# Two layers of attention: the first pass of scores over four heads at once, in quarters of the array's rows

## The chip, the cores and the metric

The kernel runs on one core of a Trainium2 chip. Its time is the device time of one execution in microseconds, the median of three runs. Below, PE is the matmul engine (TensorE), PEld its weight loads, DVE is VectorE, ACT is ScalarE, POOL is GpSimd, SP is SyncE, which issues the DMAs.

## The reference

There are 16 samples. `x` and `ctx` are 256 x 512 each, in fp32. The mask is all ones.

```
# layer 0 (a non-local block; C = 256 channels, CI = 128, N = 512)
g, phi  = g_w @ ctx + g_b,  phi_w @ ctx + phi_b            # 128 x 512
theta   = theta_w @ x + theta_b                            # 128 x 512
y       = (theta^T phi / 512) g^T                          # computed as theta^T (phi g^T)
x1      = batchnorm(w_w @ y^T + w_b) + x                   # 256 x 512
# layer 1 (cross attention, 16 heads of 32)
a       = layernorm(ctx) * gamma + beta
Q, K, V = x1 @ Wq^T,  a @ Wk^T,  a @ Wv^T
attn    = softmax(mask(Q_h K_h^T / sqrt(32)))              # 256 x 256 for each head h
out     = x1 + tanh(gate) * (concat_h(attn V_h) @ Wo^T)
```

## The kernel before, in words

**Numbers in two parts.** Most products are done in a one-pass fp32 format of less precision (F32R). So each operand is cut into a high part and a low part (the rest), and `product` adds three passes: high x high, high x low, low x high. ACT writes the high parts out of PSUM, DVE or POOL the low parts. Attention itself (`attend`) uses plain fp32 matmuls, each of which shows as two in the trace, on strips of 32 columns of the array, one for each of four heads.

**Scores are computed twice.** The softmax subtracts each query's maximum. The first pass, `scores(n)` (line 1042), computes the scores of one head with queries on the partitions, and DVE takes the row maxima, negated, into `nmx` (line 809). PE transposes eight heads' maxima (`maxima_transposed`, line 1056), DVE writes them in a high and a low part to `mrow` (lines 816 and 818), and DMAs put them into rows 97 and 98 of `qst`. The second pass, `scores_t(k)` (line 1079), computes the transposed scores, with the maxima subtracted by two more rows of the product, and ACT takes the exponential (line 515).

**The stack.** A head has only 32 rows of Q and K. For both passes the parts are stacked: `kst` holds K high in rows 0 to 31, again in 32 to 63, K low in 64 to 95, the mask in row 96; `qst` holds Q high, Q low, Q high again and ones. One matmul over 97 rows then gives the three passes and the mask. The stack is built for every sample in two halves of eight heads: ACT moves the high parts (line 541), SP's DMAs bring the low parts (line 255) and copy the high ones (line 262). All of a half count on one semaphore, `half_in`. The unstacked parts lie in `ks` and `qs`, four groups of four heads, each head on its own 32 partitions; `qs` shares its memory with `gp` (the parts of phi and g).

**Turns.** All engines run a program `turn(cb, nb, pb)`, 14 of them in a loop: sample cb attends, nb (the next) projects, pb (the one after) is prepared. On PE a turn is: 16 `scores_t` of cb with nb's products laid between (M = phi g^T at line 975, A from M, w_y, K tiles, x1's transposes, Q tiles) and three `attend`; then V products, the last `attend`, and 16 `scores` of nb. Between these lie the other V products (line 916, tile C), O products (tile E), the transposes of the maxima, and pb's phi and g, layer-norm transposes (line 925) and theta. The order is written out by hand. Waits are on semaphores, and an engine does its instructions in order, so what stands behind a waiting one waits too.

**Banks of the first pass.** PSUM has eight banks. `scores(n)` writes D0, D1, ST0, ST1 in rotation for n below 10 and then ST0 and ST1 alone, since D0 and D1 are wanted for pb's transposes. From n = 4 on it waits for the maximum that frees its bank, while the maxima of the other banks go on. Its other waits are `half_in` (the stack, at n = 0 and n = 8), `QL_done` (Q's low part written) and the exponentials of the last two heads of cb.

Of the kernel before, what the change touches and what calls it, by code (L numbers as in the profile page):

```python
# [12 lines left out]
P = 128  # L13
# [22 lines left out]
def two_layer_cross_attention(  # L36
# [19 lines left out]
    with ExitStack() as ctx:  # L56
# [42 lines left out]
        ones = sb("ones", [P, DH])  # L99
        neg_half = sb("neg_half", [P, 2])  # L100
# [5 lines left out]
        mask_row = sb("mask_row", [B, C], F32R)  # L106
# [48 lines left out]
        SB = [(DB + ST)[n % 4] if n < 10 else ST[n % 2] for n in range(H)]  # L155
# [29 lines left out]
        q_moved = [sem(f"q_moved{i}", 4) for i in range(2)]  # L185
        mrow_in, stored = sem("mrow_in", 64), sem("stored", 16)
# [51 lines left out]
        def _(sp):  # L238
# [38 lines left out]

            def load_weight(n):
                for k0, k1, place in stage[n]:
                    sp.dma_start(place, big[n][1][k0 * P:k1 * P, :].rearrange("(k p) n -> p k n", p=P)  # L280
                                 ).then_inc(stage_in[n][0], 16)
# [26 lines left out]
            def turn(cb, nb, pb):  # L308
                if pb is not None and cb is not None:
                    load_c(pb)  # L310
                if nb is not None:
                    stack_k(nb, 0)
                    if cb is None:
                        stack_k(nb, 1)
# [36 lines left out]
        def _(pool):  # L351
            pool.memset(ident[:, :], 0.0).then_inc(ident_set[0], 1)
            pool.memset(ones[:, :], 1.0).then_inc(const_done[0], 1)
# [267 lines left out]
        def _(dve):  # L621
# [35 lines left out]
            def phi_g_cast(s, i):  # L657
                after(dve, pg32_done, s, i + 1)
# [74 lines left out]
            def turn(cb, nb, pb):  # L733
# [73 lines left out]
                def maximum(n):  # L807
                    after(dve, pre_full, nb, n + 1)
                    dve.tensor_reduce(nmx[:, :, n], SB[n][:, :].rearrange("p (a s) -> p a s", a=2),  # L809
# [58 lines left out]
                if projects:  # L868
                    for n in range(10):
                        maximum(n)  # L870
                if attends:
                    final(0)
                if projects:
                    maximum(10)
                    maxima_rows(0)
                    maximum(11)
                    maximum(12)
                if pb is not None:
                    phi_g_high(pb, 0)
                if projects:  # L880
                    maximum(13)
                if pb is not None:
                    phi_g_high(pb, 1)
                if projects:
                    maximum(14)
                    maximum(15)
# [20 lines left out]
        def _(pe):  # L907
# [11 lines left out]
            def a_transposed(s_, nb):  # L919
                after(pe, xhat_done, s_, 2)  # L920
                for d in range(KN):
                    if d % 2 == 0 and nb is not None:
                        after(pe, max_done, nb, 9 + d // 2)
# [43 lines left out]
            def turn(cb, nb, pb):  # L967
# [96 lines left out]
                def scores_t(k):  # L1064
# [3 lines left out]
                    if k == 0 and is_first(cb):  # L1068
                        pe.wait_ge(stack_set[0], 16)
                    if k % 8 == 0:  # L1070
                        after(pe, mrow_in, cb, 32 * (k // 8 + 1))
# [85 lines left out]
                for k in range(H):  # L1157
# [48 lines left out]
                V_AT = {0: (4, 6), 1: (6, 10), 2: (10, 13), 3: (13, 17), 4: (17, 19), 5: (19, 21), 6: (21, 24)}  # L1206
                for n in range(H if projects else 0):
                    scores(n)
# [73 lines left out]
```

## Time and profile before

| | |
|---|---|
| median of 3 runs | 772.71 us (772.44 to 773.89) |
| the profiled execution | 771.48 us |
| its span, first to last instruction | 769.6 us |
| PE busy | 752.9 us, 98%, 6024 matmuls |
| DVE busy | 587.5 us, 76% |
| ACT busy | 517.6 us, 67% |
| POOL busy | 355.6 us, 46% |
| granted clock of TensorE, mean | 0.995 |

Engine names are as above. "L12" is line 12 of the kernel. A tile is named as out<-in with buffer numbers left out: D<-kst,qst is a matmul into bank D0 or D1 from the stack. Matmuls are pipelined and their ends are modelled, so a busy PE isn't PE at its peak, and a matmul's duration is longer than the distance to the next one. The chain of waits is followed back from the last instruction to what released each step.

### The profile page before, as it was taken

What the parts mean: (1) busy time and instruction counts of PE and PEld (TensorE: products, weight loads), DVE (VectorE), ACT (ScalarE), POOL (GpSimd) and SP (SyncE); (2) the same over time, 40 slices, a digit from 0 to 9 for tenths busy, and PEclk for the clock granted to TensorE, in tenths of its full rate; (3) what the DMA queues carried; (4) which work ended last, traced back from release to release, by engine and by line L of the source; (5) the groups of instructions that cost most, each with busy time, mean ns of one, the idle gap of its engine ahead of it and who ended that gap; (6) DMA issues with size and microseconds to landing.
All of it is one profiled execution on the core that took longest, in us unless ns stands there. A gap on an engine that the chain in (4) does not pass through costs nothing.

```text
span 769.6 us, 17826 instructions
## 1 busy us (share of the span) xinstructions
PE 752.9 (98%) x6024; PEld 642.4 (83%) x6024; DVE 587.5 (76%) x1016; ACT 517.6 (67%) x870; POOL 355.6 (46%) x363
## 2 busy tenths in 40 slices
PE   6988999999999999999999999999999999999998
PEld 6877888888889888888888889888888888889875
DVE  7667777867878687777968778787787968787686
ACT  5576867667585766867667585776758677586733
POOL 4354455445445453455455445553444545445501
PEclk9999999999999999999999999999999999999999
DMA  8341513224141332413224142322513134150221
GB/s 272 93 114 41 127 57 87 54 69 123 56 110 49 94 79 69 123 56 89 49 74 118 56 123 61 85 63 69 123 56 96 43 88 105 63 130 30 58 56 56
DMA packets 33686, 64.73 MB, mean 84 GB/s; under 512 B 7410, under 2 KB 9090, under 8 KB 31618
## 3 DMA queue, kind: packets, MB, share of 16 engines
q1 hardware_dynamic: 33666, 64.46, 30.8%
q8 instruction: 12, 0.20, 0.1%
q14 instruction: 8, 0.07, 0.0%
HBM read 21.90 MB, written 8.40 MB: 39 GB/s over the span
## 4 chain that ended last, share of the span: by engine, by line
PE 91%; DVE 3%; DMA 2%; ACT 1%; SPq 1%; issue 1%; ACTq 0%; DVEq 0%
PE D L916 23%; PE C L916 22%; PE E L916 11%; PE ST L1079 8%; PE PV L1103 8%; PE ST L1042 5%; PE PV L1113 3%; PE D L1042 3%; PE PV L975 2%; PE C L1000 2%; PE D L925 2%; DMA qst<-qst 1%; SPq L255 1%; PE PV L1056 1%; ACT kst L541 1%
## 5 line engine op out<-in xcount | busy, mean ns | idle before, releaser
L420 POOL TENSOR_TENSOR pts<-pt 128x256 f32<-128x256 f32 x240 | 174.9, 742 | 216.8 <-ACT pt L515 142.6
L515 ACT ACTIVATE pt<-ST 128x512 f32<-128x512 f32 x248 | 138.9, 587 | 106.4 <-PE ST L1079 106.4
L753 DVE RECIPROCAL rec<-PV 128x256 f32<-128x256 f32 x62 | 109.0, 1758 | 26.1 <-PE PV L1113 22.2
L809 DVE TENSOR_REDUCE nmx<-ST 128x2 f32<-128x512 f32 x160 | 106.7, 683 | 11.6 <-PE ST L1042 10.4
L916 PE MATMUL C<-wv,cs 128*128 128x512 f32 x384 | 109.3, 396 | 0.0
L916 PE MATMUL D<-cs,wk 128*128 128x256 f32 x768 | 101.1, 281 | 0.0
L916 PE MATMUL D<-xs,wq 128*128 128x256 f32 x768 | 100.7, 281 | 0.0
L916 PE MATMUL E<-wo,os_ 128*128 128x512 f32 x360 | 99.7, 399 | 0.1
L1079 PE MATMUL ST<-qst,kst 99*128 99x256 f32 x496 | 96.5, 292 | 0.0
L916 PEld LDWEIGHTS D<-cs,wk 128*128 128x128 f32 x768 | 95.0, 188 | 0.2
L916 PEld LDWEIGHTS D<-xs,wq 128*128 128x128 f32 x768 | 94.9, 188 | 0.0
L1079 PEld LDWEIGHTS ST<-qst,kst 99*128 99x128 f32 x496 | 75.2, 190 | 16.2 <-ACT pt L515 7.0
L541 ACT ACTIVATE qst<-gp 32x512 fp32r<-32x512 f32 x128 | 80.7, 630 | 4.1
L541 ACT ACTIVATE kst<-ks 32x512 fp32r<-32x512 f32 x128 | 80.4, 628 | 2.7
L809 DVE TENSOR_REDUCE nmx<-D 128x2 f32<-128x512 f32 x96 | 63.2, 688 | 13.0 <-PE D L1042 13.0
L916 PEld LDWEIGHTS E<-wo,os_ 128*128 128x128 f32 x360 | 62.4, 189 | 9.8 <-DVE res L829 0.4
L916 PEld LDWEIGHTS C<-wv,cs 128*128 128x128 f32 x384 | 64.4, 189 | 6.3
L1042 PE MATMUL ST<-kst,qst 97*128 97x256 f32 x320 | 67.0, 293 | 0.2
L1103 PE MATMUL PV<-pt,vt 128*32 128x256 f32 x992 | 66.4, 385 | 0.0
L399 POOL TENSOR_TENSOR os_<-a,os_ 128x512 fp32r<-128x512 f32 x30 | 38.9, 1297 | 57.1 <-DVE os_ L769 57.1
L1042 PEld LDWEIGHTS ST<-kst,qst 97*128 97x128 f32 x320 | 56.0, 191 | 9.8 <-DVE nmx L809 1.1
L736 DVE TENSOR_TENSOR ks<-D,ks 128x512 fp32r<-128x512 f32 x32 | 22.1, 692 | 50.1 <-ACT ks L526 50.1
(123 smaller groups left out, 1219.2 us busy)
## 6 DMA issues: line engine op xcount, KB each, us to landing
cin<-ctx SPq DMA_DIRECT2D x16, 512.0 KB, 3.7
xin<-x SPq DMA_DIRECT2D x16, 512.0 KB, 4.5
kst<-ks SPq DMA_DIRECT2D x128, 64.0 KB
kst<-kst SPq DMA_DIRECT2D x32, 256.0 KB
qst<-gp SPq DMA_DIRECT2D x128, 64.0 KB
qst<-qst SPq DMA_DIRECT2D x32, 256.0 KB
out<-res SPq DMA_DIRECT2D x15, 512.0 KB, 3.0
pt<-wkT SPq DMA_DIRECT2D x1, 1024.0 KB, 8.0
```

The source lines that it names most:

```text
L399: pool.tensor_tensor(os_[:, 1, 2 * i:2 * i + 2, :], o32[:, 2 * i:2 * i + 2, :], os_[:, 0, 2 * i:2 * i + 2, :].bitcast(F32), ALU.subtract). ...
L420: pool.tensor_tensor(pts[:, k % 4, :], pt[:, k % 8, 0:C], pt[:, k % 8, C:2 * C], ALU.add).then_inc(pts_done[0], 1)
L515: act.activation(pt[:, k % 8, :], TB[k % len(TB)][:, :], ACT.Exp, scale=SCALE).then_inc(exp_done[0], 1)
L541: act.activation(dst[0:DH, n:n + 2, :], src[DH * j:DH * j + DH, 0, 2 * half:2 * half + 2, :].bitcast(F32), ACT.Copy).then_inc(moved[half][ ...
L736: dve.tensor_tensor(dst, bank_[:, :].rearrange("p (a t) -> p a t", a=2), hi.bitcast(F32), ALU.subtract).then_inc(done[0], 1)
L753: dve.reciprocal(rec[:, :], src[:, C:2 * C]).then_inc(rec_done[0], 1)
L809: dve.tensor_reduce(nmx[:, :, n], SB[n][:, :].rearrange("p (a s) -> p a s", a=2), AX.X, ALU.max, negate=True).then_inc(max_done[0], 1)
L916: last = pe.matmul(dst, left(a, k), right(b, k), start=(n == 0), stop=(n == len(jobs) - 1))
L1042: last = pe.matmul(SB[n][:, t * C:(t + 1) * C], qst[0:R_MASK + 1, n, t * P:(t + 1) * P], kst[0:R_MASK + 1, n, :], start=True, stop=True)
L1079: last = pe.matmul(TB[k % len(TB)][:, s * C:(s + 1) * C], kst[0:R_ALL, n, s * P:(s + 1) * P], qst[0:R_ALL, n, :], start=True, stop=True)
L1103: pe.matmul(dst[DH * j:DH * j + DH, 0:C], vt[:, s, DH * h:DH * h + DH], pt[:, (g % 2) * 4 + j, s * C:(s + 1) * C], start=(s == 0), stop=(s ...
L1113: last = pe.matmul(dst[DH * j:DH * j + DH, C:2 * C], ones[:, :], pts[:, j, :], start=True, stop=True)
```

## The change

The first pass no longer reads the stack. `scores(q)`, now four calls instead of sixteen, computes heads 4q to 4q + 3. Each head's 32 rows of `qs` and `ks` lie on their own 32 partitions and so in their own 32 rows of the array, and each head writes its own bank (D0, D1, ST0, ST1). For each half of the queries there are four matmuls that add the mask (one row of ones times a mask row, laid on partitions 0, 32, 64 and 96 by four new DMAs a sample) and then three passes of four matmuls over 32 rows.

With it come: other waits of `scores`; the wait for the stack before the second pass and, on DVE, before the rounding of phi and g, as `gp` is the memory from which the stack is filled; another order of DVE's maxima; V and O products in four blocks between the four `scores`, the next sample's phi, g, transposes and theta behind them; and in the first half of the turn K tiles 0 and 1 at k = 1, M at k = 2 (was 1), A at k = 4 (was 3).

```diff
-        SB = [(DB + ST)[n % 4] if n < 10 else ST[n % 2] for n in range(H)]
+        SB = DB + ST
...
+            def load_mask(s):
+                after_plain(sp, pre_full, s, 0)
+                if is_first(s):
+                    sp.wait_ge(bias_stored[0], 16)
+                for j in range(4):
+                    sp.dma_start(mask_rows[DH * j:DH * j + 1, :].bitcast(F32),
+                                 mask_bias[s].rearrange("(o n) -> o n", o=1)).then_inc(mask_in[0], 16)
...
             def phi_g_cast(s, i):
+                for h in range(2):
+                    after(dve, half_in[h], s, 0)
...
                 if projects:
-                    for n in range(10):
+                    for n in range(8):
+                        maximum(n)
+                    maxima_rows(0)
+                    for n in range(8, 12):
                         maximum(n)
                 if attends:
                     final(0)
                 if projects:
-                    maximum(10)
-                    maxima_rows(0)
-                    maximum(11)
-                    maximum(12)
+                    for n in range(12, 16):
+                        maximum(n)
                 if pb is not None:
                     phi_g_high(pb, 0)
...
-                def scores(n):
-                    if n == 0:
-                        if is_first(nb):
-                            pe.wait_ge(qst_set[0], 16)
-                    if n % 8 == 0:
-                        after(pe, half_in[n // 8], nb, HALF_IN)
-                    if n < 2:
-                        after(pe, QL_done, nb, n + 1)
-                    elif n >= 4:
-                        after(pe, max_done, nb, n - 3 if n < 12 else n - 1)
-                    elif cb is not None:
-                        after(pe, exp_done, cb, 13 + n)
+                def scores(q):
+                    if q == 0:
+                        after(pe, QL_done, nb, 2)
+                        after(pe, mask_in, nb, 64)
+                        if cb is not None:
+                            after(pe, exp_done, cb, H)
+                    else:
+                        after(pe, max_done, nb, 4 * q)
                     for t in range(2):
-                        last = pe.matmul(SB[n][:, t * C:(t + 1) * C], qst[0:R_MASK + 1, n, t * P:(t + 1) * P],
-                                         kst[0:R_MASK + 1, n, :], start=True, stop=True)
-                    last.then_inc(pre_full[0], 1)
+                        rows = slice(t * P, (t + 1) * P)
+                        for j in range(4):
+                            pe.matmul(SB[j][:, t * C:(t + 1) * C], one_row[DH * j:DH * j + 1, :],
+                                      mask_rows[DH * j:DH * j + 1, :], start=True, stop=False)
+                        for a, b in PASSES:
+                            for j in range(4):
+                                head = slice(DH * j, DH * j + DH)
+                                last = pe.matmul(SB[j][:, t * C:(t + 1) * C], qs[head, a, q, rows], ks[head, b, q, :],
+                                                 start=False, stop=((a, b) == PASSES[-1]))
+                                if t == 1 and (a, b) == PASSES[-1]:
+                                    last.then_inc(pre_full[0], 1)
...
                     if k % 8 == 0:
+                        after(pe, half_in[k // 8], cb, HALF_IN)
                         after(pe, mrow_in, cb, 32 * (k // 8 + 1))
...
                         if k == 1:
+                            k_tile(0)
+                            k_tile(1)
+                        if k == 2:
                             m_product()
-                            k_tile(0)
-                        if k == 3:
+                        if k == 4:
                             a_product()
-                            k_tile(1)
...
+                if projects:
+                    scores(0)
+                    if attends:
+                        v_matmuls(4, 14)
+                    scores(1)
+                    if attends:
+                        v_matmuls(14, 24)
+                        o_matmuls(0, 3)
+                    scores(2)
+                    maxima_transposed(0)
+                    if attends:
+                        o_matmuls(3, 12)
+                    scores(3)
+                if pb is not None:
+                    phi_g(pb, 0, nb)
+                    phi_g(pb, 1, nb)
+                    a_transposed(pb, nb)
+                    theta(pb)
```

## Rows read from the trace of the kernel before

**Rows 1.** Part 1 of the page: engine, busy us (share of the span), instructions.

```profile
PE 752.9 (98%) x6024; PEld 642.4 (83%) x6024; DVE 587.5 (76%) x1016; ACT 517.6 (67%) x870; POOL 355.6 (46%) x363
```

**Rows 2.** Part 4 of the page: the chain that ended last, by engine.

```profile
PE 91%; DVE 3%; DMA 2%; ACT 1%; SPq 1%; issue 1%; ACTq 0%; DVEq 0%
```

**Rows 3.** The list of waits: who waited for whom, us in total, times, longest.

```profile
PEld D L1042 <- DMA qst<-qst: 4.1, 6, 2.1
```

**Rows 4.** PE in order of time: start, us, instruction, operands, count.

```profile
338.53 0.64 PE L1079 MATMUL ST<-qst,kst 99*128 99x256 f32 x4
...
705.30 0.64 PE L1079 MATMUL ST<-qst,kst 99*128 99x256 f32 x4
```

**Rows 5.** Groups of line 1042: operands, count | busy us, mean ns | idle before.

```profile
L1042 PE MATMUL ST<-kst,qst 97*128 97x256 f32 x320 | 67.0, 293 | 0.2
...
L1042 PE MATMUL D<-kst,qst 97*128 97x256 f32 x192 | 40.4, 294 | 2.6 <-DMA qst<-qst 2.3
...
L1042 PEld LDWEIGHTS D<-kst,qst 97*128 97x128 f32 x192 | 34.3, 189 | 17.0 <-issue 4.9 <-DMA qst<-qst 4.1 <-DVE nmx L809 1.4
```

**Rows 6.** The chain in order of time, 300 to 350: start, us, piece.

```profile
318.84 0.43 PE D L1042 x2
...
319.73 0.24 PE D L1042 x2
...
322.08 0.93 PE C L916 x4
...
331.25 1.43 PE C L916 x12
...
332.92 0.88 PE D L925 x8
...
334.03 1.39 PE C L916 x6
...
335.66 1.41 PE E L916 x6
337.07 0.22 PE PV L1056 x2
...
339.16 0.96 PE PV L975 x8
```

**Rows 7.** Weight loads in windows of 0.06 us (317.30, 317.33) and at 318.7.

```profile
317.33 0.13 PEld L1103 LDWEIGHTS PV<-pt,vt 128*32 128x32 f32 x4 [0.36 <-issue]
...
317.33 0.16 PEld L1103 LDWEIGHTS PV<-pt,vt 128*32 128x32 f32 x8 [0.36 <-issue]
...
318.76 0.30 PEld L1042 LDWEIGHTS D<-kst,qst 97*128 97x128 f32 x2 [0.41 <-issue]
```

**Rows 8.** DVE in order of time, 316 to 341, in the first pass.

```profile
321.57 1.28 DVE L809 TENSOR_REDUCE nmx<-D 128x2 f32<-128x512 f32 x2
322.77 1.28 DVE L809 TENSOR_REDUCE nmx<-ST 128x2 f32<-128x512 f32 x2
...
330.19 0.40 DVE L816 CAST mrow<-PV 8x256 fp32r<-8x256 f32 x1
...
330.97 1.27 DVE L809 TENSOR_REDUCE nmx<-ST 128x2 f32<-128x512 f32 x2
```

**Rows 9.** DVE in order of time, between the products M and A.

```profile
340.16 0.29 DVE L774 TENSOR_SCALAR m<-PV 128x128 f32<-128x128 f32 x1 [0.48 <-PE PV L975]
...
341.27 0.29 DVE L781 TENSOR_TENSOR ms<-m,ms 128x128 fp32r<-128x128 f32 x1
```

**Rows 10.** PE in order of time, the first sample's scores and what follows.

```profile
45.27 0.64 PE L1042 MATMUL D<-kst,qst 97*128 97x256 f32 x4
...
61.24 0.71 PE L1079 MATMUL ST<-qst,kst 99*128 99x256 f32 x4
```

**Rows 11.** Stretches: from, to, length, busy of PE, PEld, DVE, ACT, POOL; granted clock.

```profile
48.70:52.20 3.50, 1.59 (x11) 1.49 (x11) 2.88 (x6) 3.50 (x5) 2.15 (x2) 0.91 0.18 40
52.20:55.60 3.40, 3.40 (x21) 3.40 (x19) 2.49 (x6) 1.15 (x2) 3.40 (x2) 0.59 0.03 7
```

More of the change, by code:

```diff
@@ L99, in two_layer_cross_attention @@
         ones = sb("ones", [P, DH])
+        one_row = sb("one_row", [P, P], F32R)
         neg_half = sb("neg_half", [P, 2])
@@ L105, in two_layer_cross_attention @@
         mask8 = sb("mask8", [B, C], U8)
-        mask_row = sb("mask_row", [B, C], F32R)
+        mask_rows = sb("mask_rows", [P, C], F32R)
+        mask_row = mask_rows[0:B, :]
         no_key = sb("no_key", [B, 1])
@@ L185, in two_layer_cross_attention @@
         q_moved = [sem(f"q_moved{i}", 4) for i in range(2)]
+        mask_in = sem("mask_in", 64)
         mrow_in, stored = sem("mrow_in", 64), sem("stored", 16)
@@ L312, in turn @@
                     stack_k(nb, 0)
+                    load_mask(nb)
                     if cb is None:
@@ L352, in _ @@
             pool.memset(ident[:, :], 0.0).then_inc(ident_set[0], 1)
+            pool.memset(one_row[:, :].bitcast(F32), 1.0)
             pool.memset(ones[:, :], 1.0).then_inc(const_done[0], 1)
@@ L808, in maximum @@
                     after(dve, pre_full, nb, n + 1)
-                    dve.tensor_reduce(nmx[:, :, n], SB[n][:, :].rearrange("p (a s) -> p a s", a=2),
+                    dve.tensor_reduce(nmx[:, :, STN[n]], SB[n % 4][:, :].rearrange("p (a s) -> p a s", a=2),
                                       AX.X, ALU.max, negate=True).then_inc(max_done[0], 1)
@@ L873, in turn @@
                 if projects:
-                    maximum(10)
-                    maxima_rows(0)
-                    maximum(11)
-                    maximum(12)
+                    for n in range(12, 16):
+                        maximum(n)
                 if pb is not None:
                     phi_g_high(pb, 0)
-                if projects:
-                    maximum(13)
-                if pb is not None:
                     phi_g_high(pb, 1)
-                if projects:
-                    maximum(14)
-                    maximum(15)
                 if projects and not attends:
@@ L922, in a_transposed @@
                     if d % 2 == 0 and nb is not None:
-                        after(pe, max_done, nb, 9 + d // 2)
+                        after(pe, max_done, nb, 13 + d // 2)
                     for s in range(KC):
@@ L1069, in scores_t @@
                         pe.wait_ge(stack_set[0], 16)
+                    if k == 0 and is_first(cb):
+                        pe.wait_ge(qst_set[0], 16)
                     if k % 8 == 0:
+                        after(pe, half_in[k // 8], cb, HALF_IN)
                         after(pe, mrow_in, cb, 32 * (k // 8 + 1))
@@ L1203, in turn @@
                     attend(G - 1)
-                V_AT = {0: (4, 6), 1: (6, 10), 2: (10, 13), 3: (13, 17), 4: (17, 19), 5: (19, 21), 6: (21, 24)}
-                for n in range(H if projects else 0):
-                    scores(n)
-                    if attends and n in V_AT:
-                        v_matmuls(*V_AT[n])
-                    if n == 10:
-                        maxima_transposed(0)
-                    if attends and 6 <= n < 10:
-                        o_matmuls(3 * n - 18, 3 * n - 15)
-                    if pb is None and 11 <= n < 15:
-                        o_matmuls(3 * n - 21, 3 * n - 18)
-                    if pb is not None and n in (11, 12):
-                        phi_g(pb, n - 11, nb)
-                    if pb is not None and n == 13:
-                        a_transposed(pb, nb)
-                    if pb is not None and n == 14:
-                        theta(pb)
+                if projects:
[16 more added lines that the diff above has]
+                    theta(pb)
+                elif projects:
+                    o_matmuls(12, 18)
+                    o_matmuls(18, 24)
                 if pb is not None and attends:
```

## The prediction

> **What bounds the kernel now.** I read the busy shares first. PE is busy 752.9 us of a span of 769.6 [rows 1]; that share alone proves little, since matmul ends are modelled, so the chain that ended last comes next: 91% of it is PE, DVE 3%, DMA 2% [rows 2]. The list of waits then says what the removed condition is worth: before the first pass PE's weight loads waited 4.1 us in all for the copy inside the stack (6 times) [rows 3]. So PE is given work without a gap, and a change can gain only by taking work from PE; every new gap on PE is lost time. From row to row of a steady turn (one sample attends, the next projects, a third is prepared) the first scores of the second pass start at 338.53 and eight turns later at 705.30: 45.85 us a turn [rows 4].
>
> **The matmuls.** The first pass is 192 + 320 = 512 matmuls in the trace, 32 a sample, over 97 rows [rows 5]. In the chain told in order of time, two of them take 0.24 us, so 0.12 us each; four of 512 columns take 0.93, so 0.233 each [rows 6]. The change makes 128 a sample: 4 turns of scores(q), 2 halves of the queries, 4 matmuls for the mask and 3 x 4 for high and low parts. If the four of one quartet run side by side, a quartet costs what one costs now: 32 x 0.12 = 3.8 us, the same as before, no gain and no loss. If they don't, they cost more. Nothing of before is cut into rows, but attend() cuts the array into four strips of 32 columns, and there it can be seen: a stretch of 60 ns catches four loads that together last 0.13 us, and the next 60 ns catch eight in 0.16 [rows 7]. Four more loads within 0.03 us is some 7 ns each: neither issue nor the strips hold them apart. A load of 128 columns, in contrast, holds its part of the array for 0.11 us (two of them last 0.30, one 0.19 [rows 5, 7]). The lower end for a quartet is 0.12 us (its columns must be streamed); the upper end, if loads to different rows queue, is 4 x 0.11 = 0.43 to 0.44. I take 0.12, as the nearest row is that of the strips. Against it stands the Trainium skill, "TensorE: Matmul & The Clock Gate", the section on packing small matmuls: four row tiles were measured 3.07 times as fast as one after another, not four times. By that a quartet would be an estimated 0.12 x 4 / 3.07 = 0.156, some 1.1 us more a turn; no run here shows it.
>
> **The change of shape of the array.** After attend() the first two full matmuls take 0.43 us where two others take 0.24 [rows 6]: 0.2 us a change, with the first weight load exposed. Now four blocks of scores are each entered and left: 8 changes where one was. Entering I also put at 0.2 (bounds 0 and 0.3, the length of the two exposed loads [rows 7]). Those that fall into a wait below cost nothing.
>
> **The new waits are the main term.** scores(q) fills all four banks, so from q = 1 it waits for the maxima of all four of the block before. That wait blocks PE's whole queue: the V products, O products, transposes, and the next sample's phi, g and theta behind it. Before, each of these maxima ran beside the filling of another bank. DVE starts the first maximum at 321.57, after it normalised the last attention group; this the change can't move. Maxima follow each other in 0.60 us (two start 1.20 apart), one lasts 0.69 [rows 8]. On the clock of the profiled turn:
> scores(0) starts at 318.77 as now (the low part of Q is ready), 0.96 + 0.1 for the first load, ends 319.8; change 0.2; ten V products 2.33: PE is at scores(1) at 322.4. DVE has four maxima at 321.57 + 1.80 + 0.69 = 324.06. **Wait 1.7 us.**
> scores(1) 324.1 to 325.2. A matmul lasts 0.29 against a pace of 0.12 [rows 5], so DVE sees it 0.17 later: maxima 325.4 to 327.9. PE: change 0.2, 13 products 3.03, at 328.4. No wait.
> scores(2), entered with 0.2: 328.6 to 329.6, change and two transposes (0.22) to 330.0. DVE writes the maxima's rows first (330.19 to 330.97 in the trace, the same work, 0.78 us), then four maxima, 330.97 to 333.46 [rows 8]. PE has nine O products, 2.10, to 332.1. **Wait 1.4 us.**
> scores(3) 333.5 to 334.6, change 0.2. Then what follows without the first pass: phi and g 2 x 1.43, transposes 0.88, theta 1.39, O 1.41, transposes 0.22, O 1.40 [rows 6] (the last O products as long as the ones before them), 8.16 us: 342.96, where before it was 338.53. The last four maxima (334.8 to 337.3) are covered by phi and g. The wait for the stack, now before phi and g are rounded and before the second pass, costs nothing: the stack was in before the ninth scores in the old order, some 6 us earlier than the rounding. Sum 4.4 us.
> **The step moved to k = 2.** From the end of the product M to its low part DVE needs four short operations, from 340.16 to 341.27 + 0.29 = 341.56 [rows 9]; M ended, as PE counts, at 339.16 + 0.96 = 340.12 on the chain [rows 6], so 1.45 us. Now product A comes behind only two pairs of scores (k = 3 and 4), 0.48 us, where it had a K tile of 1.43 between: **wait 1.0 us.** w_y behind A is covered by attend(0).
> A steady turn: 4.4 + 1.0, rounded with the releases' delay to 5.5 us; 14 such turns 77 us. The last projecting turn prepares no sample and waited for DVE already in the old order; I count 3.6 for it, an estimate.
> **The first sample** has no V or O products to lay between. Its scores start at 45.27 and the second pass at 61.24 [rows 10]. Four blocks of 1.07 + 0.17 + 2.49 with the rows and transposes reach the end of scores(3) at some 58.6, and phi, g, transposes and theta take 5.6 more: 64.1, so 2.9 us; M behind the K tiles adds 1. And after PE's long waits the granted clock fell: 0.59 in the stretch from 52.2 to 55.6 [rows 11], between its levels 2.4 and 1.2 GHz. I allow one more us for a second such stretch: 5 in all. Removed there is the wait for the stack, 1.9 of it, already inside these times.
> **Small edits.** Four DMAs of a mask row a sample and their issues on SP (about 0.6 us each, by the stack's) delay the stack and x by 2.4 us; both have several us until used: nothing, at most 2 us once. The row of ones is one set-up memset. The wait for all 16 exponentials is met, since attend(3) had it.
> **Sum** 77 + 3.6 + 5 = 85.6 us on the profiled execution's 771.5 us (span 769.6, 1.9 around it; the median of the runs is 772.7, 0.2% above): 857 us.
>
> **Rivals.**
> (a) **The rows don't overlap their loads.** A load waits for the matmul in its rows: 0.11 + 0.12 = 0.23 a quartet. Scores(0)'s 0.9 us more falls into its wait, the other three stay: 2.6 more a turn, 41 us with the first sample: 898. For: only column strips are seen overlapping. Against: full matmuls load the next weights beneath the present one, and strips too.
> (b) **The loads queue**, 0.43 a quartet. Each block is 3.5 us instead of 1.07: four times 2.5, less the first wait, which is then covered (1.7, and 0.2 of the third): 8 us more a turn, 120 to 125 in all: 980. The same skill page, on loading weights, says that 32 rows take as long to load as 128; whether side by side, no row of this trace tells.
> (c) **The clock falls in every turn.** Three waits of 1.0 to 1.7 us in 51 us; if each turn has a stretch like that of 52.2 to 55.6 [rows 11], it costs 3.4 x (1 - 0.59) = 1.4 us: 878. Against: the stretch before that one had PE busy 1.59 us of 3.50, and in a steady turn PE works between the waits.
> (d) **Not slower.** If the wait for the stack is what sets the turn (DMA's 2% of the chain, 15 us), and the four maxima are ready when PE comes to scores(1), the time is 771.5 - 15 + 5 = 761, or 768 if only the 4.1 us of rows 3 are had. It decides if the filling behind scores(0) is over 5.3 us long (318.77 to 324.06); it is 3.6. DVE would have to be ready 1.7 us sooner, and no edit starts it sooner.
> (e) That it doesn't do what it says: tiles of 32 rows could be run as full matmuls one after another, 128 x 0.12; that is (b) within a few us.
>
> **How the numbers follow.** Forecast 0.68 (its own range 836 to 875: changes of shape free, -9, the waits 20% smaller, -12; or quartets up to 0.15 us, +15, and the first sample +3), (c) 0.08, (a) 0.10, (b) with (e) 0.10, (d) 0.04. The range 834 to 903 leaves out (b), (d) and a little of the forecast's own spread, under 2 in 10. A measurement can tell 0.2% from no change. Slower 0.95: all but (d) and a hundredth; faster 0.03, same 0.02, the parts of (d) and what lies beside it.
>
> **What would show it.** Right: L1042's successor with 128 matmuls a sample and four starts within some 0.03 us, quartets 0.12 apart; a turn of 51.3 us; PE idle before scores(1), before scores(3) and before product A, put down to DVE's maxima and ms, in sum about 4 us a turn; nothing waits for the mask rows. Wrong: quartets over 0.2 us apart (a, b); turns of 46 us (d); the granted clock under 0.95 in steady turns (c).

## The result, and the profile after

The changed kernel takes 862.41 us (median of 4 runs, 861.08 to 862.74) beside 772.58 us of the kernel before (also 4 runs, 770.80 to 773.89): a ratio of 1.1161, 95% interval 1.1136 to 1.1187. The forecast was 857 us. The profiled execution has a span of 859.3 us, 89.7 more than before.

First the chain that ended last, by engine and by line, as in [rows 2] for the kernel before:

```profile
PE 79%; DVE 16%; issue 4%; DVEq 1%; DMA 0%
PE D L927 21%; PE C L927 19%; PE E L927 7%; PE PV L1120 7%; DVE nmx L825 7%; PE ST L1096 7%; PE D L1055 4%; PE PV L1130 3%; DVE rec L769 3%; PE D L1050 3%; PE PV L986 2%; PE C L1011 2%; PE D L936 2%; PE PV L1070 1%; DVE mrow L832 1%
```

PE held 91% of the chain; now it holds 79%, and DVE went from 3% to 16%, with the maxima (L825), the reciprocal of the last attention group (L769) and the maxima's rows (L832). DMA, 2% before, is gone: what the change meant to remove, it removed. The list of waits says where PE stands still (who waited for whom, us in total, times, longest):

```profile
PE D L1050 <- DVE nmx L825: 51.9, 33, 3.3
...
PE E L927 <- DVE ms L797: 12.3, 15, 0.8
```

In the list of the kernel before, the largest wait of PE's matmuls was 3.4 us. Now there are 51.9 us before blocks of scores and 12.3 us, 15 times 0.82, before product A. PE in order of time shows one first pass (start, us, instruction, operands, count, idle before and who ended it). Line 1050 is the mask's matmul, line 1055 one of 32 rows, line 1096 the second pass:

```profile
407.94 0.38 PE L1050 MATMUL D<-mask_rows,one_row 1*128 1x256 f32 x2
407.95 0.39 PE L1050 MATMUL ST<-mask_rows,one_row 1*128 1x256 f32 x2
408.17 0.28 PE L1055 MATMUL D<-ks,gp 32*128 32x256 f32 x2
408.17 0.28 PE L1055 MATMUL ST<-ks,gp 32*128 32x256 f32 x2
408.29 0.28 PE L1055 MATMUL D<-ks,gp 32*128 32x256 f32 x2
...
409.10 2.60 PE L927 MATMUL C<-wv,cs 128*128 128x512 f32 x10
413.27 0.38 PE L1050 MATMUL D<-mask_rows,one_row 1*128 1x256 f32 x2 [1.57 <-DVE nmx L825]
...
417.65 0.39 PE L1050 MATMUL D<-mask_rows,one_row 1*128 1x256 f32 x2
...
422.63 0.38 PE L1050 MATMUL D<-mask_rows,one_row 1*128 1x256 f32 x2 [1.34 <-DVE nmx L825]
...
432.05 0.64 PE L1096 MATMUL ST<-qst,kst 99*128 99x256 f32 x4
...
791.39 0.66 PE L1096 MATMUL ST<-qst,kst 99*128 99x256 f32 x4
```

The reader is to see three things. The two rows at 408.17 are four matmuls on four banks that start together, and the next ones follow at 408.29: a quartet in 0.12 us, the distance between matmuls over 97 rows in [rows 6]. Second, of the four blocks the second and the fourth come behind a wait, the first and the third don't. Third, the distance from 432.05 to 791.39 is seven turns: 51.33 us a turn, against 45.85 in [rows 4].

DVE in order of time, in the same pass (the lines that answer to [rows 8]):

```profile
410.74 1.28 DVE L825 TENSOR_REDUCE nmx<-D 128x2 f32<-128x512 f32 x2
411.94 1.28 DVE L825 TENSOR_REDUCE nmx<-ST 128x2 f32<-128x512 f32 x2
414.53 1.29 DVE L825 TENSOR_REDUCE nmx<-D 128x2 f32<-128x512 f32 x2 [1.32 <-PE ST L1055]
...
419.32 0.41 DVE L832 CAST mrow<-PV 8x256 fp32r<-8x256 f32 x1 [2.31 <-PE PV L1070]
...
420.11 1.27 DVE L825 TENSOR_REDUCE nmx<-D 128x2 f32<-128x512 f32 x2
```

Now DVE waits for PE as well: 1.32 us for the second block, 2.31 for the transposes. In the turn of [rows 8] the longest wait of DVE for scores was this one:

```profile
326.37 0.69 DVE L809 TENSOR_REDUCE nmx<-ST 128x2 f32<-128x512 f32 x1 [0.53 <-PE ST L1042]
```

A block of four banks makes PE and DVE take turns.

### The profile page after: what moved, and what is told of

It is laid out like the page before. It is cut to its first block, busy times and chain, and to the rows that moved or that the text cites. A ratio compares the mean times of both kernels' runs of the same rounds, so it can differ in the third digit from the quotient of the medians.

```text
span 859.3 us, 20965 instructions
## 1 busy us (share of the span) xinstructions
PE 782.4 (91%) x7560; PEld 646.7 (75%) x7560; DVE 590.6 (69%) x1016; ACT 517.4 (60%) x870; POOL 363.4 (42%) x364
## 4 chain that ended last, share of the span: by engine, by line
PE 79%; DVE 16%; issue 4%; DVEq 1%; DMA 0%
PE D L927 21%; PE C L927 19%; PE E L927 7%; PE PV L1120 7%; DVE nmx L825 7%; PE ST L1096 7%; PE D L1055 4%; PE PV L1130 3%; DVE rec L769 3%; PE D L1050 3%; PE PV L986 2%; PE C L1011 2%; PE D L936 2%; PE PV L1070 1%; DVE mrow L832 1%
## 5 line engine op out<-in xcount | busy, mean ns | idle before, releaser
L769 DVE RECIPROCAL rec<-PV 128x256 f32<-128x256 f32 x62 | 108.9, 1757 | 20.3 <-PE PV L1130 16.4
L825 DVE TENSOR_REDUCE nmx<-D 128x2 f32<-128x512 f32 x128 | 82.1, 682 | 38.0 <-PE ST L1055 29.5
L927 PE MATMUL C<-wv,cs 128*128 128x512 f32 x384 | 101.6, 408 | 0.0
L927 PE MATMUL E<-wo,os_ 128*128 128x512 f32 x360 | 95.8, 403 | 0.0
L1050 PE MATMUL D<-mask_rows,one_row 1*128 1x256 f32 x256 | 43.4, 335 | 51.9 <-DVE nmx L825 51.9
L927 PEld LDWEIGHTS C<-wv,cs 128*128 128x128 f32 x384 | 69.6, 190 | 17.7
L1050 PEld LDWEIGHTS D<-mask_rows,one_row 1*128 1x128 f32 x256 | 24.3, 186 | 77.8 <-DVE nmx L825 65.8
L825 DVE TENSOR_REDUCE nmx<-ST 128x2 f32<-128x512 f32 x128 | 81.6, 678 | 0.0
L398 POOL TENSOR_TENSOR gp<-pg,gp 128x512 fp32r<-128x512 f32 x30 | 45.7, 1525 | 78.7 <-DVE gp L675 78.7
L494 ACT ACTIVATE a<-D,vec 128x256 f32<-128x256 f32 x64 | 32.3, 556 | 72.4 <-PE D L936 72.4
L384 POOL TENSOR_TENSOR cs<-cin,cs 128x1024 fp32r<-128x1024 f32 x15 | 36.0, 2397 | 82.4 <-ACT cs L465 82.4
```

The source lines that it names most:

```text
L384: pool.tensor_tensor(cs[:, 1, :], cin[:, :, :].rearrange("p k n -> p (k n)"), cs[:, 0, :].bitcast(F32), ALU.subtract).then_inc(cL_done[0], 1)
L398: pool.tensor_tensor(gpv[:, 2 * i:2 * i + 2, :, 1, :], src, gpv[:, 2 * i:2 * i + 2, :, 0, :].bitcast(F32), ALU.subtract).then_inc(pgL_done ...
L769: dve.reciprocal(rec[:, :], src[:, C:2 * C]).then_inc(rec_done[0], 1)
L825: dve.tensor_reduce(nmx[:, :, STN[n]], SB[n % 4][:, :].rearrange("p (a s) -> p a s", a=2), AX.X, ALU.max, negate=True).then_inc(max_done[0 ...
L927: last = pe.matmul(dst, left(a, k), right(b, k), start=(n == 0), stop=(n == len(jobs) - 1))
L1050: pe.matmul(SB[j][:, t * C:(t + 1) * C], one_row[DH * j:DH * j + 1, :], mask_rows[DH * j:DH * j + 1, :], start=True, stop=False)
```

## The experiments

All differ from the changed kernel. A turn is the distance between first `scores_t` of neighbouring steady turns in the trace; times are medians.

**Blocks from the stack.** Same order, same waits, but each block by eight matmuls over 97 rows.

```diff
-                    for t in range(2):
...
+                    if q % 2 == 0:
+                        after(pe, half_in[q // 2], nb, HALF_IN)
+                    for j in range(4):
+                        n = STN[4 * q + j]
+                        for t in range(2):
+                            last = pe.matmul(SB[j][:, t * C:(t + 1) * C], qst[0:R_MASK + 1, n, t * P:(t + 1) * P],
+                                             kst[0:R_MASK + 1, n, :], start=True, stop=True)
+                        last.then_inc(pre_full[0], 1)
```

> The changed kernel with its order and its waits, but each block of four heads computed by eight matmuls over 97 rows of the stack, as before the change. Theory (the waits for four maxima at once are the main cost, the changes of the array's shape the small one, and quartets side by side cost what one matmul does): a block keeps its 0.96 us, the changes of shape go, about 1 us a turn less: turns of 50.3 us, 847 us (843 to 852); the wait before scores(1) grows to 1.8 us. Rival (matmuls in 32 rows themselves are the cost): back to 775 to 790.

Measured 856.53 us (ratio 1.1118), above the range of 843 to 852. The rival is out: with no matmul in 32 rows left, nearly all of the loss stays. Turns are of two lengths, 50.63 us (seven of the thirteen steady ones) and some 52.15 (six); the first is 0.33 over what the theory said. The longer ones, which make the miss, are taken up below. The wait of PE for the maxima is as in the changed kernel, a little longer:

```profile
PE D L1054 <- DVE nmx L825: 53.6, 33, 3.3
```

The first matmuls of scores(1) in one turn, PE in order of time:

```profile
409.62 0.74 PE L1054 MATMUL D<-kst,qst 97*128 97x256 f32 x4 [1.79 <-DVE nmx L825]
```

So rows instead of the stack cost 51.33 - 50.63 = 0.70 us a turn, net of a wait before scores(1) that is 0.22 us shorter with them (1.57 instead of 1.79): some 0.9 us for the changes of the array's shape. This kernel's turn is 4.78 us over the 45.85 of the kernel before, and none of that can come from matmuls in 32 rows: it is order and waits. The next experiment gives 0.7 of it to product A, and some 4 us are left. Of these 3.1 stand in the trace as PE waiting for four maxima (1.79 and 1.33). No run hands the banks back one by one in the new order, so how the rest divides between the four banks at a time and the order laid around them isn't shown.

**K tile 1 behind M.**

```diff
                         if k == 1:
                             k_tile(0)
-                            k_tile(1)
                         if k == 2:
                             m_product()
+                            k_tile(1)
```

> The changed kernel with K tile 1 laid behind the product M (k = 2) instead of ahead of it. Theory (product A waits for M's low part because nothing but four matmuls lies between): the 0.82 us of idle before A in each turn goes, 15 turns: 12 us less, 850 us. Rival (the wait is only passed on, to w_y or to the K tiles): 860 to 862.

Measured 857.23 us. The wait before A is gone from the trace, and the short turns are 50.60 us, 0.73 less where 0.82 were expected. But five of the 13 steady turns are 52.1, so only 5 us arrive instead of 12.

**Three quartets.** Without the mask in the first pass.

```diff
-                        for j in range(4):
-                            pe.matmul(SB[j][:, t * C:(t + 1) * C], one_row[DH * j:DH * j + 1, :],
-                                      mask_rows[DH * j:DH * j + 1, :], start=True, stop=False)
...
-                                                 start=False, stop=((a, b) == PASSES[-1]))
+                                                 start=((a, b) == PASSES[0]), stop=((a, b) == PASSES[-1]))
```

> The changed kernel without the mask in the first pass: the four matmuls of one row are left out, 96 row matmuls a sample instead of 128 (the maximum is then taken without the mask). Theory (a quartet costs 0.12 us): a block is 0.23 us shorter; the first block's gain falls into the wait before scores(1), the other three count: 0.7 us a turn, 10 us in all, 852 us. Rival (matmuls of one row cost nothing beside the others, or the pace of a block is set by DVE alone): 860 to 862.

Measured 854.41 us where 852 was expected; short turns 50.59 (0.74 less, as the theory has it) and five of 52.1.

**Maxima first.** DVE takes the first four maxima and then normalises the last attention group.

```diff
+                if projects:
+                    for n in range(4):
+                        maximum(n)
                 if attends:
                     attended(3)
                 if projects:
-                    for n in range(8):
+                    for n in range(4, 8):
                         maximum(n)
```

> The changed kernel with DVE's first four maxima ahead of its normalising of the last attention group. Theory (the wait before scores(1) lasts because DVE starts its maxima only after that group): the wait of 1.57 us goes; DVE then has the group between the fourth and fifth maximum, 2.6 us, so PE waits some 0.6 us before scores(2): 1.0 us a turn less, 847 us. Rival (something else, the banks or the rows, holds scores(1)): no less than 860.

Measured 856.00 us, 9 over the forecast; short turns 50.45 (0.88 less where 1.0 was expected), and six of 51.9. The waits of PE for the maxima, against 51.9 us in the changed kernel:

```profile
PE D L1053 <- DVE nmx L825: 37.1, 33, 3.3
```

A steady turn has no wait before scores(1) any more and 0.60 before scores(2), as expected; the 1.33 before scores(3) stays. So it was DVE's late start that held scores(1).

**Head by head.** Same 128 matmuls, another order in the program: one head's mask and three passes, then the next head's.

```diff
                         for j in range(4):
...
-                        for a, b in PASSES:
-                            for j in range(4):
-                                head = slice(DH * j, DH * j + DH)
+                            head = slice(DH * j, DH * j + DH)
+                            for a, b in PASSES:
```

> The changed kernel with the same 128 row matmuls a sample in another order: the mask and the three passes of one head, then the next head. Theory (matmuls overlap only with neighbours in other rows; a successor in the same rows comes 0.12 us later): 26 steps of 0.12 us a block instead of 8, 3.0 us instead of 0.96, less what falls into the waits: 6 to 9 us a turn, 960 to 1000 us. Rival (the engine sorts them out of its queue): 862.

Measured 872.69 us (one run), far from the 960 to 1000 of my theory. PE in order of time, one block:

```profile
313.54 0.39 PE L1050 MATMUL D<-mask_rows,one_row 1*128 1x256 f32 x2 [1.46 <-DVE nmx L825]
313.57 0.39 PE L1050 MATMUL ST<-mask_rows,one_row 1*128 1x256 f32 x2
313.76 0.29 PE L1054 MATMUL D<-ks,gp 32*128 32x256 f32 x2
313.79 0.29 PE L1054 MATMUL ST<-ks,gp 32*128 32x256 f32 x2
313.88 0.29 PE L1054 MATMUL D<-ks,gp 32*128 32x256 f32 x2
...
314.82 0.50 PE L927 MATMUL C<-wv,cs 128*128 128x512 f32 x1
```

The masks of all four heads start within some 0.05 us, though in the program three matmuls of head 0 stand between the first and the second. By the program the first matmul of head 3 is the thirteenth, and it starts ahead of the second: each quarter of the rows takes its own next matmul. The block ends 1.28 us after its start (313.54 to 314.82) instead of 1.16 (413.27 to 414.43); the turn is 51.70 us, 0.37 more, and three of the 13 steady turns are 53.2.

**Whole heads.** Does that hold for any distance? All eight matmuls of a head, then the next head's.

```diff
-                    for t in range(2):
-                        rows = slice(t * P, (t + 1) * P)
-                        for j in range(4):
+                    for j in range(4):
+                        for t in range(2):
+                            rows = slice(t * P, (t + 1) * P)
...
```

> The changed kernel with all eight matmuls of a head (mask and three passes, both halves of the queries) one behind the other, then the next head: the four heads' row groups are as far apart in program order as they can be, 24 matmuls between the first of head 0 and the first of head 3. Theory (each quarter of the rows takes its own next matmul, whatever stands between in the program): the first of head 3 starts some 0.08 us behind the first of head 0, and a block takes about 1.2 us instead of 1.0: 868 to 875 us. Rival (the engine looks only some matmuls ahead, and the sixteen of the kernel that went head by head were within that): blocks of 2 us and more, over 900 us.

Measured 1016.32 us (one run). PE in order of time, the block's beginning and what follows it:

```profile
305.75 0.38 PE L1051 MATMUL D<-mask_rows,one_row 1*128 1x256 f32 x1
305.97 0.52 PE L1054 MATMUL D<-ks,gp 32*128 32x256 f32 x3
306.33 0.39 PE L1051 MATMUL D<-mask_rows,one_row 1*128 1x256 f32 x2
306.45 0.62 PE L1054 MATMUL D<-ks,gp 32*128 32x256 f32 x6
...
308.69 0.59 PE L1069 MATMUL PV<-ident,nmx 128*8 128x128 f32 x2
```

The first four matmuls of head 0 run alone; at 306.33 its fifth and the first of head 1 start together. So with eight to a head only two heads overlap, and the block lasts 2.94 us. The rival is right in kind: the engine looks only so far ahead. That reach isn't a count of matmuls, as head 3's first, twelve matmuls on, was taken at once in the kernel before this one, and head 1's first, eight on, is not taken here. What fits both is that four matmuls of one quarter can stand ahead and a fifth holds up what is behind it; five to seven of one quarter weren't run.

The turn is some 10 us longer (61.2 in the mean of the steady ones). Four blocks longer by 1.78 make 7.1 of it, less the waits before scores(1) (in every turn) and scores(3) (in nine of 13), into which the longer blocks grow: 2.5 in the mean. The rest is the clock: in the mean steady turn it is at its lower level for 12.1 us, in most turns in four falls, each at the end of a block or right behind it, and 0.894 in the mean of the run. Most of these falls have no wait of PE ahead of them.

**The first sample kept busy.** Transposes of the identity into the free bank E in its three waits.

```diff
+            def warm_e(n):
+                for _ in range(n):
+                    pe.transpose(EB[:, 0:P], ident[:, :], ident[:, :])
...
                     scores(0)
                     if attends:
                         v_matmuls(4, 14)
+                    else:
+                        warm_e(22)
...
+                    else:
+                        warm_e(22)
...
+                    else:
+                        warm_e(28)
```

> The changed kernel with transposes of the identity into the free bank E in the three waits of the first sample (22, 22 and 28). Theory (part of the first sample's extra 10 us is the granted clock that falls behind PE's waits): the clock of the stretch 52 to 75 goes back to 1.0, phi and g take 3.1 us instead of 4.9, the first two K tiles 3.1 instead of 4.4: 4 us less, 858 us. Rival (the first sample is held by DVE alone): the clock goes up and the time stays.

Measured 857.87 us, 4.5 less. The stretch from 52 to 62 us (busy us and count of PE, PEld, DVE, ACT, POOL; granted clock) of the changed kernel:

```profile
52.00:62.00 10.00, 5.83 (x71) 4.88 (x72) 5.11 (x10) 1.22 (x2) 5.69 (x2) 0.50 0.02 4
```

and of this one:

```profile
52.00:62.00 10.00, 9.71 (x128) 8.93 (x127) 7.03 (x13) 1.89 (x4) 6.39 (x2) 1.00 0.01 2
```

The clock is 2.4 GHz instead of 1.2; the second pass starts at 64.92 instead of 67.96, and the first turn is 53.36 us instead of 56.19. That is 5.9 us, and not all of it stays in the profiled execution: two of its steady turns are 52.9 us, though they run the same program as the changed kernel's of 51.33.

**Waits filled.** K tile 1 behind M, and in PE's first pass another order:

```diff
...
                     scores(0)
                     if attends:
-                        v_matmuls(4, 14)
+                        v_matmuls(4, 20)
                     scores(1)
                     if attends:
-                        v_matmuls(14, 24)
-                        o_matmuls(0, 3)
+                        v_matmuls(20, 24)
+                        o_matmuls(0, 9)
                     scores(2)
                     maxima_transposed(0)
                     if attends:
-                        o_matmuls(3, 12)
+                        o_matmuls(9, 12)
+                    if pb is not None:
+                        phi_g(pb, 0, nb)
+                        phi_g(pb, 1, nb)
                     scores(3)
+                if attends and projects:
+                    o_matmuls(12, 18)
                 if pb is not None:
-                    phi_g(pb, 0, nb)
-                    phi_g(pb, 1, nb)
                     a_transposed(pb, nb)
+                if projects:
+                    maxima_transposed(1)
+                if attends and projects:
+                    o_matmuls(18, 24)
+                if pb is not None:
                     theta(pb)
...
```

> The changed kernel with more work in each wait: 16 V products behind scores(0), the other 4 and 9 O products behind scores(1), the last 3 O products and phi and g behind scores(2), O products behind scores(3), theta last; K tile 1 behind M. Theory (waits can be filled, only the changes of shape can't): waits of 0.2 us before scores(1), 0.1 before scores(3), none before A: turns of 47.5 to 48, 808 to 813 us. It stays above the kernel before, by the changes of shape and a short wait for DVE at the turn's end.

Measured 839.26 us (ratio 1.0885) where 808 to 813 were expected; all steady turns 49.73 to 49.77 us, 1.6 less than the changed kernel's, where I expected 3.5. The waits of PE:

```profile
PE D L927 <- DVE cs L694: 23.0, 15, 3.0
PE D L1050 <- DVE nmx L825: 10.3, 17, 2.6
```

The waits between the blocks went nearly all. In their place PE waits 1.43 us a turn at the first K tile for the low part of the normalised context, which DVE writes behind its maxima and the rounding of phi and g. The rows of that place (DVE, POOL, PE):

```profile
417.19 2.36 DVE L694 TENSOR_TENSOR cs<-a,cs 128x512 fp32r<-128x512 f32 x2
...
417.35 1.65 POOL L398 TENSOR_TENSOR gp<-pg,gp 128x512 fp32r<-128x512 f32 x1 [0.36 <-DVE gp L675]
...
419.60 1.69 PE L927 MATMUL D<-cs,wk 128*128 128x256 f32 x12 [1.43 <-DVE cs L694]
```

The work moved forward on PE; DVE's didn't. And DVE's last piece takes longer: of the two operations in the first row the second lasts 1.75 us, where in the kernel before it lasts 0.69 and in the changed kernel 0.82. In every steady turn of this kernel it starts while POOL's operation of the second row is under way, and ends 0.54 us behind it. In the changed kernel too it starts behind POOL's and ends 0.54 us behind it; in the kernel before POOL is idle at that point. So some 0.9 of the 1.43 us are this longer operation, and the rows say that it waits for POOL's, though no run takes POOL's away.

**Waits filled, three quartets.** The same, without the mask.

> As the kernel with the filled waits, and without the mask in the first pass (96 row matmuls a sample; the maximum is taken without the mask). Theory: now all four blocks count, 0.9 us a turn less: 796 to 800 us, still over 772. If waits come back in place of the shorter blocks: 805 and more.

Measured 825.29 us where 796 to 800 were expected, on top of a base that had missed by some 28; turns of 49.02, 0.72 less where the theory has 0.9. Part of the first block's gain still falls into the wait before scores(1), which grows from 0.18 to 0.40 us. The shorter turns make 9.5 us in the 13 steady ones; the first sample with the first turn and the last projecting turn gained 2.6 each.

**Waits filled, high x high only.** Mask and one pass, two quartets instead of four.

```diff
-                        for a, b in PASSES:
-                            for j in range(4):
-                                head = slice(DH * j, DH * j + DH)
-                                last = pe.matmul(SB[j][:, t * C:(t + 1) * C], qs[head, a, q, rows], ks[head, b, q, :],
-                                                 start=False, stop=((a, b) == PASSES[-1]))
+                        for j in range(4):
+                            head = slice(DH * j, DH * j + DH)
+                            last = pe.matmul(SB[j][:, t * C:(t + 1) * C], qs[head, 0, q, rows], ks[head, 0, q, :],
+                                             start=False, stop=True)
...
```

> As the kernel with the filled waits, but the first pass adds only the mask and high x high: 64 row matmuls a sample, two quartets for each half of the queries instead of four. The maximum is then a less exact one, which the softmax divides out, as both passes of it use the same number. Theory (a turn's end is now set by a chain that goes to and fro between a block on PE and four maxima on DVE, so a block's own length counts in each of three links): 0.46 us x 3 to 4 a turn, 1.4 to 1.9: turns of 47.9 to 48.3, 811 to 818 us. Rival (DVE's own work alone sets the end of the turn): 825 to 839.

Measured 816.61 us (ratio 1.0573); turns of 48.44, 1.3 less than with all passes. PE lost 1.87 us of work a turn (16 quartets of 0.117), and 1.3 of it arrived, a little under the 1.4 to 1.9 of the theory; the time is within the 811 to 818 expected. PE's wait at the first K tile is still 1.44 us, so DVE comes to that place earlier by as much as PE does, and the rival, that DVE's own work alone sets the end of the turn, is out. Even so the turn is 2.6 us over the kernel before: with half of the first pass left out, blocks of four don't get back to 45.85.

**One wait filled with idle work.** K tile 1 behind M, and 12 transposes in the wait before scores(1).

```diff
                         v_matmuls(4, 14)
+                        warm_e(12)
                     scores(1)
```

> As the kernel with K tile 1 behind M, with 12 transposes of the identity into the free bank E (1.3 us) in the wait before scores(1). They compute nothing that is used. Theory (the turns of 52.1 us among those of 50.6 are turns in which the granted clock fell after one of the two long waits): the turn stays at 50.6, and the falls right behind the wait before scores(1) go; those behind the wait before scores(3) may stay: 6 longer turns become 3 or fewer, 851 to 855 us. Rival (the falls have nothing to do with the waits): as many as before, 857.

Measured 854.97 us, within the range, but not for the reason given: short turns stay at 50.59, and five of the 13 steady ones are still 52.1, where three or fewer were expected. But the place moved. In the kernel without the transposes three of five falls of the clock in steady turns began some 32.5 us into the turn, behind the wait before scores(1), and two at 42.5, behind the one before scores(3). Here all five begin at 42.6 to 43.0. Stretches of this kernel before, at and behind one fall (columns as above), and PE's block and its phi and g:

```profile
413.20:416.60 3.40, 2.34 (x11) 1.58 (x9) 3.00 (x6) 2.28 (x4) 3.40 (x2) 1.00 0.02 5
...
418.60:422.00 3.40, 3.40 (x19) 3.40 (x18) 3.04 (x6) 0.00 (x0) 0.15 (x1) 0.51 0.00 0
422.00:425.40 3.40, 3.40 (x22) 3.04 (x22) 1.59 (x3) 2.16 (x5) 2.43 (x2) 0.99 0.00 0
```

```profile
416.87 0.39 PE L1054 MATMUL D<-mask_rows,one_row 1*128 1x256 f32 x2 [1.33 <-DVE nmx L825]
...
418.03 4.63 PE L927 MATMUL C<-wpg,cs 128*128 128x256 f32 x24
```

Most of the wait lies in the first stretch, the clock is at 0.51 in the last but one, and the 24 matmuls take 4.63 us instead of the 3.14 that they take in the changed kernel: 1.5 us a fall. Maxima first, in which the wait before scores(1) is gone too, shows the same: its six falls all begin 42.6 to 42.7 us into the turn. So in these kernels the falls stand behind whichever long wait is left, and one wait less doesn't make them fewer; my count for this run was wrong. A long wait isn't the only way to a fall: whole heads has falls without one.

## Why the prediction was right, step by step

The sum was 85.6 us more; measured are 89.7 on the span. Most terms held by themselves, and one, the first sample, was half of what it should have been. By its terms:

- **Quartets side by side, 0.12 us.** Right: starts 0.12 apart at 408.17 and 408.29, and without one of four quartets a turn is 0.74 shorter where 0.7 was expected. Rivals (a) and (b) are out for the order of the change. The measured ratio of 3.07 that the Trainium skill gives for four row tiles of 512 columns ("TensorE: Matmul & The Clock Gate", on packing small matmuls), which I had weighed as 0.156 us a quartet, doesn't hold here. In whole heads the matmuls of head 0, running alone, are 0.12 apart too (three in 0.52 us with a length of 0.28), and 4 x 0.12 / 0.12 is four times.
- **The wait before scores(1), 1.7 us.** Right: 1.57 of idle behind a modelled end that lies 0.17 after the point at which PE could go on. Maxima first takes it away.
- **No wait before scores(2); 1.4 before scores(3).** Right: none, and 1.34 of idle with the same 0.17.
- **The wait before A, 1.0.** Right: 0.82 of idle and the same 0.17.
- **Changes of shape.** Predicted 8 at 0.2, with those before or behind a wait hidden; by the blocks from the stack 0.7 us a turn, or 0.9 but for the shorter wait, are left of them.
- **A steady turn 5.5 us longer.** 5.48: 51.33 against 45.85. The last projecting turn: 3.6 predicted, 46.02 - 42.44 = 3.58; the prediction names what differs there but works out no sum, so that this one comes within 0.02 proves little.
- **The first sample: this term was mis-sized.** I had 5 us, for the start of the second pass and one more stretch at a low clock. The start of the second pass moved from 61.24 [rows 10] to 67.96, 6.7 us, and the first turn is 8.9 us longer instead of 5.5; 0.8 come back in the second turn, which had been longer than the steady ones before. That makes 9.4 us (6.7 + 3.5 - 0.8) instead of 5. The reason is the clock: it was at 0.50 through the whole of 52 to 62, and not for one stretch like that of [rows 11]. The kernel that kept PE busy there gets 5.9 us of it back in those two places, and the 3.5 left are near the 3.9 that the prediction had for waits and M without its one us for the clock.
- **The four mask DMAs and the wait for the stack on DVE at nothing.** Right: neither is in the list of waits; DMA has 0% of the chain.
- **Rivals (d) and (e).** Out: the turn is 51.33 us and not 46, and quartets are 0.12 apart and not 4 x 0.12.
- **Rival (c), the clock falling in every turn,** is not what happened in the profiled execution of the changed kernel: its steady turns are alike within 0.05 us. But it isn't idle talk. In five variants with one or both of the long waits, five or six of 13 steady turns have a fall of 1.5 us, with head by head it is three, with the first sample kept busy two. This is what my expectations missed, by 9.5 us for the blocks from the stack, 7 for K tile 1 behind M, 2 for three quartets and 9 for maxima first, though their short turns came out as expected within 0.35. Nor is the changed kernel quite spared: its three other executions have spans of 860.5 to 860.9 us instead of 859.3 and a granted clock of 0.982 to 0.984 instead of 0.986. One stretch like that of 418.60 to 422.00 above lowers the mean over 860 us by 0.002 (3.4 x 0.49 / 860), so that is an estimated one or two falls more. What decides in which turn the clock falls stays open: the same steady turn, with the same waits, is seen with a fall and without.

What I took for granted in the expectation for the filled waits, and the run corrected: that the waits are a matter of PE's order alone. With other work laid into them only 1.6 of 3.5 us came back, since PE then waits behind the turn's first scores_t for DVE, whose last operation there also takes longer.

## What to carry to other kernels

Count for each bank, and not for each instruction, how the consumer hands it back. A producer that fills all banks at once and a consumer that empties them one by one take turns instead of overlapping; here that, with the order that goes with it, cost some 4 of 5.5 us a turn, though the matmuls themselves cost no more. Packing four products of 32 rows pays only where it replaces four full-length matmuls by one quartet: these 32 rows with three passes and a mask needed as many quartets as the stacked operand needed matmuls.

A forecast for a kernel without slack can be made by carrying two clocks by hand, PE's and DVE's, through one turn of the trace; here it gave the steady turn within 0.05 us. What such a sum misses is the clock: in the first sample it was short by 4.4 us, and in the variants by 1.5 us for each fall.

## What the runs showed of the hardware

- Matmuls in different quarters of the rows overlap though others stand between them in the program: blocks of 1.16 us (alternating), 1.28 (four of one quarter together) and 2.94 (eight together, where only two quarters overlap). Each quarter here also has its own bank; matmuls over 97 rows to the same four banks stay 0.12 us apart, so it isn't the banks. Weight loads overlap too: four loads of 128 columns and four matmuls fit into each 0.12 us.
- In a block four matmuls of 32 rows on four banks start within some 0.01 us of each other.
- Behind waits of PE of 1.3 to 1.8 us the granted clock fell to its lower level in some turns and not in others, 1.5 us lost each time. In the three kernels with filled waits none of the 39 steady turns has a fall, though PE waits 1.4 us before a K tile in each.
- The clock also fell with no such wait, behind blocks in which only one or two quarters of the rows worked at a time (whole heads, 12.1 us a turn at the lower level).
- The operation that rounds the normalised context on DVE lasts 0.69 us with POOL idle. Where it starts while POOL works on the parts of phi and g, it ends 0.54 us behind POOL's operation, after 0.82 us (changed kernel) or 1.75 (waits filled).
